# Row stores beside k-means, one-hots and token sums in its last segment, the cluster tables and layer 1's projection inside the attention phase

**Profiler page.** The page is one execution under the profiler, slowest core; times in us unless marked ns, Lnnn a source line. Parts: engine busy times, 40 slices in busy tenths (PEclk is TensorE's granted clock), DMA queues, the critical chain, the costliest instruction groups (busy, mean ns, idle before and its releaser), DMA issues. The chain is left out here.

```text
span 4809.8 us, 70200 instructions
## 1 busy us (share of the span) xinstructions
PE 3411.1 (71%) x26496; PEld 1782.0 (37%) x26516; DVE 3085.3 (64%) x5049; ACT 1827.2 (38%) x3468; POOL 25.5 (1%) x20
## 2 busy tenths in 40 slices
PE   4665895665895665895665793669669876987697
PEld 4554224553224553224554223312332232234223
DVE  5887765887765887764888664367248525833682
ACT  2332463332462332462332470137215521742272
POOL 0000000000000000000000000000000000000000
PEclk7776896776796776796776795879788976988697
DMA  1000101000101000101000100120010001100210
GB/s 55 0 0 0 43 15 45 0 0 0 43 15 45 0 0 0 43 15 45 0 0 0 43 15 0 35 74 24 5 58 25 15 5 68 29 1 5 68 29 5
DMA packets 83489, 104.74 MB, mean 22 GB/s; under 512 B 12112, under 2 KB 50384, under 8 KB 83280
## 3 DMA queue, kind: packets, MB, share of 16 engines
q1 hardware_dynamic: 75024, 88.36, 5.7%
q10 hardware_dynamic: 8256, 13.64, 0.9%
HBM read 45.35 MB, written 39.85 MB: 18 GB/s over the span
## 5 line engine op out<-in xcount | busy, mean ns | idle before, releaser
L283 PE MATMUL ps<-wt,ohp 128*128 128x100 bf16 x8448 | 638.4, 256 | 303.5 <-ACT wt L429 294.7
L724 DVE TENSOR_REDUCE shift_cols_again<-ps 128x1 bf16<-128x1024 f32 x512 | 606.9, 1222 | 219.7 <-PE ps L654 219.5
L724 DVE TENSOR_REDUCE shift_cols<-ps 128x1 bf16<-128x1024 f32 x512 | 606.7, 1222 | 185.6 <-PE ps L654 185.5
L283 PEld LDWEIGHTS ps<-wt,ohp 128*128 128x128 bf16 x8448 | 586.6, 126 | 326.5 <-issue 277.1
L717 ACT ACTIVATE probs<-ps 128x512 f32<-128x512 f32 x1024 | 543.7, 599 | 385.8 <-PE ps L672 384.4
L717 ACT ACTIVATE probs_again<-ps 128x512 f32<-128x512 f32 x1024 | 543.8, 598 | 317.2 <-PE ps L672 315.8
L654 PE MATMUL ps<-ka_again,qa_again 72*128 72x512 bf16 x1024 | 344.0, 423 | 143.8 <-DMA qa_again<-oht 128.2
L654 PE MATMUL ps<-ka,qa 103*128 103x512 bf16 x1024 | 343.4, 423 | 74.6 <-DMA qa<-oht 47.9
L672 PE MATMUL ps<-qa_again,ka_again 104*128 104x512 bf16 x1024 | 349.0, 389 | 12.7 <-ACT probs_again L717 9.3
L341 DVE TENSOR_TENSOR_SCAN prefix<-restart,dist 128x400 f32<-128x400 f32 x352 | 349.1, 992 | 12.1
L672 PE MATMUL ps<-qa,ka 104*128 104x512 bf16 x1024 | 347.6, 388 | 10.0 <-ACT probs L717 9.3
(11 more groups left out here) (301 smaller groups left out, 3621.3 us busy)
## 6 DMA issues: line engine op xcount, KB each, us to landing
split_rows<-q_parts SPq DMA_DIRECT2D x12, 768.0 KB, 5.2
split_rows<-k_parts SPq DMA_DIRECT2D x12, 768.0 KB, 8.5
qa<-split_rows SPq DMA_DIRECT2D x64, 144.0 KB
split_rows<-q_parts_again SPq DMA_DIRECT2D x12, 768.0 KB, 5.2
split_rows<-k_parts_again SPq DMA_DIRECT2D x12, 768.0 KB, 5.2
qa_again<-split_rows SPq DMA_DIRECT2D x64, 144.0 KB
ka<-split_rows ACTq DMA_DIRECT2D x32, 144.0 KB
ka<-split_rows SPq DMA_DIRECT2D x32, 144.0 KB
```

Of the source, the lines that this page charges most:

```text
L283: last = nc.tensor.matmul(out[:, half, at:at + HQ], ohp[:, hf * LANES + 2 * a + u, st * P:(st + 1) * P], flat(wt[:, hf, part * LANES + 2 * ...
L724: nc.vector.tensor_reduce(m["shift_cols"][:, st % 2, 4 * i + t:4 * i + t + 1], at(("max", n)), AX.X, ALU.max, negate=True).then_inc(s["max ...
```

**Old kernel.**

| what | value |
|---|---|
| time before, median of 3 | 4801.44 us (4800.48 to 4821.64) |
| profiled execution | 4811.47 us, span 4809.8 us |
| TensorE matmul busy | 3411.1 us (71%) |
| VectorE busy | 3085.3 us (64%) |
| ScalarE busy | 1827.2 us (38%) |
| GpSimd busy | 25.5 us (1%) |

**Task.**

```python
oh = labels[..., None] == arange(C)
cnt = oh.sum(2)
centroids = einsum('bhsc,bhsd->bhcd', oh, q) / maximum(cnt, 1)[..., None]
cs = softmax(einsum('bhcd,bhkd->bhck', centroids, k) * scale)
top_vals, top_idx = top_k(cs, 32); mass = top_vals.sum(-1)
# of each token: softmax over its own scores at its cluster's 32 keys, times mass,
# the cluster's cs at the other keys; then times v, and W_o
```

**Modification.** The rows of q are stored once instead of three times and are read with a broadcast; the row stores of layer 0 move from the projection into the k-means phase. In k-means the term of an empty cluster is made by GpSimd (three operations), and the table's three parts are the upper halves of float32 words instead of casts. The last segment makes one-hots duo by duo and TensorE sums tokens behind them. `cluster_tables` becomes a part of the attention phase: row loads are issued at its start, the reciprocal is taken of 32 columns instead of 512, and the last group's value sums and table stand in rounds 1 and 2 of the attention. `project1` becomes a part of layer 1's attention: keys first, in column halves, casts on ScalarE and subtractions on VectorE, with stores behind each part; `qa` and `ka` have no one-hot and bias rows in layer 1.

```diff
         @block.sync
         def _(sp):
             sp.dma_start(xtok[:], x_dram[bass.ds(b, 1), :, :].rearrange("o (t p) d -> p (o t) d", p=P)).then_inc(s["loaded"], 16)
-            sp.wait_ge(s["q_split"], 4)
-            for other in range(PARTS):
-                sp.dma_start(m["rows"][0, :, other].rearrange("a r s -> r a s"), m["q_parts"][:]).then_inc(s["rows_kept"], 16)
-            sp.wait_ge(s["k_split"], 4)
-            for other in range(PARTS):
-                sp.dma_start(m["rows"][1, other].rearrange("b r s -> r b s"), m["k_parts"][:]).then_inc(s["rows_kept"], 16)
-            sp.wait_ge(s["rows_kept"], 16 * 2 * PARTS)
...
+        @block.sync
+        def _(sp):
+            for part in range(PARTS):
+                sp.dma_start(m["q_rows"][:, part].rearrange("h d s -> h d s"), m["q_parts"][:, part, :]).then_inc(s["rows_kept"], 16)
+            for other in range(PARTS):
+                sp.dma_start(m["k_rows"][:, other].rearrange("u r s -> r u s"), m["k_parts"][:]).then_inc(s["rows_kept"], 16)
+            sp.wait_ge(s["rows_kept"], 16 * 2 * PARTS)
+
...
+            def token_sums(d):
+                pe.wait_ge(s["oh_ready"], d + 1)
+                for t in (2 * d, 2 * d + 1):
+                    nc.tensor.matmul(ps[:, 3584:4096], m["onesb"][:], flat(oh[:, t]), start=(t == 0), stop=(t == TILES - 1))
+                    for part in range(3):
+                        nc.tensor.matmul(ps[:, 3072:3584], m["qs"][:, part, t, :], flat(oh[:, t]),
+                                         start=(t == 0 and part == 0), stop=(t == TILES - 1 and part == 2))
...
                 assign(hf, seg, 2)
+                if final:
+                    token_sums(0)
                 if not final:
                     update(hf, seg, 0)
                 if not (first or final):
                     spread(1 - hf, seg + 2)
                 assign(hf, seg, 3)
+                if final:
+                    token_sums(1)
+                    token_sums(2)
+                    token_sums(3)
                 if not final:
                     update(hf, seg, 1)
...
-                step(nc.vector.tensor_scalar(t[:, 0], sd[:, 1], 1.0, None, ALU.max))
+                step(nc.vector.tensor_scalar(t[:, 0], sd[:, 1], 1.0, None, ALU.max), s["counts_ready"])
                 step(nc.vector.reciprocal(t[:, 1], t[:, 0]))
 
                 step(nc.vector.tensor_tensor(m["q_hi"][:], sd[:, 0], t[:, 1], ALU.mult))
                 step(nc.vector.tensor_tensor(t[:, 2], m["q_hi"][:], t[:, 0], ALU.mult))
-                step(nc.vector.tensor_tensor(t[:, 3], sd[:, 0], t[:, 2], ALU.subtract))
+                dve.wait_ge(s["kept_sum"], KEPT_STEPS * nth)
+                step(nc.vector.tensor_tensor(t[:, 3], m["kept_sum"][:, 2], t[:, 2], ALU.subtract))
                 step(nc.vector.tensor_tensor(t[:, 4], t[:, 3], t[:, 1], ALU.mult))
-                step(nc.vector.tensor_tensor(t[:, 5], m["q_hi"][:], t[:, 4], ALU.add))
-
-                step(nc.vector.scalar_tensor_tensor(out=t[:, 6], in0=sd[:, 1], scalar=0.0, in1=cent[:, u, :], op0=ALU.is_equal, op1=ALU.mult))
-                step(nc.vector.tensor_tensor(cent[:, u, :], t[:, 5], t[:, 6], ALU.add))
+                step(nc.vector.tensor_tensor(cent[:, u, :], m["q_hi"][:], t[:, 4], ALU.add))
                 step(by_groups(u), s["cent_ready"])
...
-                term, two, lane_sum, rest, parts = m["term"], m["two"], m["lane_sum"], m["rest"], m["parts"]
+                term, two, words = m["term"], m["two"], m["words"]
                 step(nc.vector.tensor_tensor(two[:], term[:, 0:PER_LANE:2], term[:, 1:PER_LANE:2], ALU.add))
-                step(nc.vector.tensor_tensor(lane_sum[:], two[:, 0], two[:, 1], ALU.add))
                 if not (isinstance(nth, int) and nth == 1):
                     dve.wait_ge(s["table_ready"], QUADS * (nth - 1))
-                step(nc.vector.tensor_copy(parts[:, 0], lane_sum[:]))
-                step(nc.vector.tensor_tensor(rest[:], lane_sum[:], parts[:, 0], ALU.subtract))
-                step(nc.vector.tensor_copy(parts[:, 1], rest[:]))
-                step(nc.vector.tensor_tensor(parts[:, 2], rest[:], parts[:, 1], ALU.subtract), s["parts_ready"])
+                step(nc.vector.tensor_tensor(words[:, 0], two[:, 0], two[:, 1], ALU.add))
+                step(nc.vector.tensor_tensor(words[:, 1], words[:, 0], high_half(words[:, 0:1])[:, 0], ALU.subtract))
+                step(nc.vector.tensor_tensor(words[:, 2], words[:, 1], high_half(words[:, 1:2])[:, 0], ALU.subtract), s["parts_ready"])
+
+            def one_hot(d):
+                dve.wait_ge(s["steps_ready"], (2 * KM_ITERS + 1) * DUOS + d + 1)
+                if d == 0:
+                    dve.wait_ge(s["oh_zeroed"], 1)
+                for t in (2 * d, 2 * d + 1):
+                    mine = oh[:, t].rearrange("p (g i) c -> p g i c", g=QUADS)
+                    theirs = step1[:, t].rearrange("p u h c -> p (u h) c").rearrange("p (i g) c -> p g i c", g=QUADS)
+                    nc.vector.tensor_copy(mine[:, :, :, 0:1], theirs[:, :, :, 0:1]).then_inc(s["first_cluster"], 1)
+                    nc.vector.tensor_tensor(mine[:, :, :, 1:CLUSTERS], theirs[:, :, :, 1:CLUSTERS], theirs[:, :, :, 0:CLUSTERS - 1],
+                                            ALU.subtract).then_inc(s["first_cluster"], 1)
+                dve.wait_ge(s["first_cluster"], 4 * (d + 1))
+                dve.sem_inc(s["oh_ready"], 1)
 
             def segment(hf, seg, first=False, final=False):
...
+            def keep(u, nth):
+                pool.wait_ge(s["counts_ready"], nth)
+                nc.gpsimd.tensor_tensor(kept[:, 0], t[:, 0], sd[:, 1], ALU.subtract).then_inc(s["kept_sum"], 1)
+                pool.wait_ge(s["kept_sum"], KEPT_STEPS * (nth - 1) + 1)
+                nc.gpsimd.tensor_tensor(kept[:, 1], kept[:, 0], cent[:, u, :], ALU.mult).then_inc(s["kept_sum"], 1)
+                pool.wait_ge(s["kept_sum"], KEPT_STEPS * (nth - 1) + 2)
+                nc.gpsimd.tensor_tensor(kept[:, 2], sd[:, 0], kept[:, 1], ALU.add).then_inc(s["kept_sum"], 1)
+
+            with nc.gpsimd.Fori(0, KM_ITERS) as it:
+                keep(0, it * 2 + 1)
+                keep(1, it * 2 + 2)
...
+def q_source(m, qa, g, i, c):
+
+    kept = m["q_rows"][QUADS * i + g].rearrange("a d s -> (a d) s")[:, c * SEQ // 2:(c + 1) * SEQ // 2]
+    return qa[0:SPLIT_ROWS, g % 2, c, i, :], kept.unsqueeze(0).broadcast_to([PARTS, PARTS * DK, SEQ // 2])
+
+
+def k_source(m, ka, g, i):
+
+    head = DK * (QUADS * i + g)
+    return ka[0:SPLIT_ROWS, g % 2, i, :], m["k_rows"][:, :, head:head + DK, :].rearrange("u v d s -> (u v) d s")
...
+            if masked:
+                for g in range(2):
+                    for i in range(QUADS):
+                        for c in range(2):
+                            sp.dma_start(*q_source(m, qa, g, i, c)).then_inc(s[("even", "odd")[g] + str(i)], 16)
+                        sp.dma_start(*k_source(m, ka, g, i)).then_inc(s[("even", "odd")[g] + str(i)], 16)
+                for g in range(2):
+                    sp.wait_ge(s["oht_ready"], g + 1)
+                    for i in range(QUADS):
+                        sp.dma_start(qa[SPLIT_ROWS:ROWS - 1, g, :, i, :], oht[CPAD * i:CPAD * i + CPAD - 1, g, :].rearrange("p (c q) -> p c q", c=2)).then_inc(s[("even", "odd")[g] + str(i)], 16)
+                for g in range(2):
+                    sp.wait_ge(s["bias_ready"], g + 1)
+                    for i in range(QUADS):
+                        sp.dma_start(ka[SPLIT_ROWS:ROWS, g, i, :], bias[CPAD * i:CPAD * (i + 1), g, :]).then_inc(s[("even", "odd")[g] + str(i)], 16)
+            if not masked:
+                sp.dma_start(ka[SEEN:SEEN + 1], m["onesb"][0:64, :]).then_inc(s["k_kept"], 16)
+                for part, (ready, count) in enumerate(((s["high_ready"], 2), (s["mid_ready"], 2), (s["low_ready"], 2))):
+                    sp.wait_ge(ready, count)
+                    for other in range(PARTS):
+                        sp.dma_start(m["k_rows"][part, other], m["k_parts"][:, part, :]).then_inc(s["k_kept"], 16)
+                sp.wait_ge(s["k_kept"], 16 * (1 + PARTS * PARTS))
+                for g in range(2):
+                    for i in range(QUADS):
+                        sp.dma_start(*k_source(m, ka, g, i)).then_inc(s[("even", "odd")[g] + str(i)], 16)
...
+            if masked:
+                cent_scores(0)
+                for g in range(QUADS - 1):
+                    cent_scores(g + 1)
+                    if g == 0:
+                        pe.wait_ge(s["oht_ready"], QUADS)
+                    turn_kept(g)
+                    sum_values(g)
+                turn_kept(QUADS - 1)
+                pe.wait_ge(s["base_read"], QUADS - 1)
...
                 if r < ROUNDS:
                     find(2 * r + 1)
+                if masked and r == 1:
+                    sum_values(QUADS - 1)
             values(ROUNDS - 1)
...
+                high(0)
+                high(1)
+                mid(0)
```

(170 more changed lines are left out.)

272 lines of the change are left out of this document (80 added, 192 removed).

**Predicted.** The prediction took serial stretches between phases and, in k-means, VectorE's chain as the bound. Layer 0's 43 us an image (172 for four) plus layer 1's 64 made 236 us saved: 4565 us, range 4500 to 4650.

**After the run.** The kernel now needs 4.4% less time.

The kernel after takes 4592.86 us (median of 4 runs, 4585.07 to 4606.34) where the kernel before takes 4811.28 us (4800.48 to 4821.64): a ratio of 0.9557, with a 95% interval of 0.9533 to 0.958. It is 218 us faster; 236 had been predicted.

What follows compares the result with a forecast made beforehand.

Steps and rivals of the forecast that it cites:

- Row stores beside k-means: Layer 0, before k-means: storing rows beside k-means cuts 9.28 us of idle VectorE to about 1.5, 8 us saved per image.
- k-means: Layer 0: each of 20 segments loses two centroid steps and two casts, counted at 0.85 us, 17 us per image.
- Sums and one-hots: Layer 0, behind k-means: sums inside the last segment remove most of a 10.21 us wait, finer one-hots cost some: 7 us.
- Start of layer 0's attention: First maxima follow the last kept pass and its transposes: 16 us, less about 5 for sums and table, 11 us per image.
- Layer 1: TensorE's 28.79 us wait for rows falls to about 13: 16 us per image, 64 us for four images.
- the attention's rounds stay as they are: Attention: its own rounds were claimed to stay unchanged; no size was given.
- The strongest way to slower: k-means: GpSimd's three chained steps take 2.127 us each, costing 448 us, time about 5010 us; chance of slower 0.03.

**Why the prediction was right in its total, and wrong on layer 1.**

**The main cause.** Of the 217 us by which the profiled span fell, 203 are layer 0's: its serial stretches shrank. About 80 us of them are a shorter chain in k-means, the rest is waiting between phases that went away. With k-means' old centroid update and old table put back alone the kernel took 4672.44 us instead of 4592.86, so that loop is worth 80 us. The other large pieces are read from the traces, as means over the four images: the row stores that no longer end the projection (8.5 us), the token sums and centroids behind k-means (10 us: 12.1 less the 1.9 that one-hots add to the last segment), and the start of the attention (15.7 us). Four times these make 137 us, of which a new wait, below, takes 12 back.

**Row stores beside k-means: right.** The forecast was that k-means would start 8 us an image earlier; it was 8.5, and in the second image the wait ahead of its first pass fell from 9.28 to 1.29 us. No run puts the stores back alone; in the trace before, they are issued up to 778.3 us, VectorE's projection ends at 777.8, and k-means starts at 787.1.

**k-means: mechanism right, sizes off in both directions.** The forecast counted 0.85 us for each of 20 segments of an image; it is 0.97 (15.04 to 14.08). Each of its two halves was mis-sized. Two centroid steps were counted at 0.44 us and gave 0.29: with the whole centroid update back on VectorE a segment took 14.37 us. GpSimd's three passes of 228, 231 and 272 ns with their hops take longer than the VectorE passes beside them, and from the count to the pass that needs them it takes 1.25 us instead of 1.01. Two casts were counted at 0.49 and gave 0.69: with the old table back too, a segment grew from 14.37 to 15.06 us. The table's own stretch on VectorE explains 0.53 of it (1.79 to 1.26 us); no run takes the rest apart.

**Sums and one-hots: right, too small.** 7 us an image were forecast, 10 measured. The token sums, now inside the last segment, trail the last one-hot by 2 us, and the reciprocal spans 32 columns instead of 512.

**Start of layer 0's attention: near in size, for the wrong part.** The forecast was that the first maxima would follow the last kept pass at once, 16 us, less 5 for the last group's sums and table squeezed into the first rounds. Measured are 15.7 us to the first exponential, less 3.1 us that later steps lost. But the move of the last group beside the first maxima is hardly part of it: with that work alone put back in front, the way from the last kept pass to the first row of shifts grew from 27.1 to 28.4 us only; before the change it was 42.4. Squeezed in, that work holds up the maxima almost as long. What paid is the rest of the change there: loads that are issued at the phase's start, and no barrier between tables and attention; no run separates these two.

The 3.1 us are a new wait, which the forecast had not. TensorE needs a row of shifts (the maxima of a step, 4 KB) for the next step's scores, and its DMA is issued behind twenty loads of the next group instead of sixteen. The list of waits of the kernel after has it (who waits, for whom, us in total, times, longest):

```profile
PE ps L645 <- DMA qa<-shift_rows: 11.1, 8, 1.9
```

Its timeline, second image of layer 0:

```profile
1204.92 2.08 SPq L570 DMA_DIRECT2D ka<-bias  x1
1208.45 0.53 SPq L599 DMA_DIRECT2D qa<-shift_rows  x1
...
1213.14 0.38 PE L645 MATMUL ps<-qa,ka 104*128 104x512 bf16 x1 [1.40 <-DMA qa<-shift_rows]
```

The last load is issued 3.5 us ahead of the shift row, which then lands after as much as 5.0 us where 1.7 is usual; before, 7 us lay between (1308.96 to 1316.02), and over all four images TensorE waited once, 0.4 us. No run takes the additional loads away.

**Layer 1: wrong, and this is the step that failed.** 16 us an image had been forecast, 64 in all; 18.2 came. The start of the image misses 3 us an image (12.8 instead of 16), the attention's rounds lost 6.6, the phases behind them 1.5.

First, TensorE's wait for the stored and reloaded rows was to fall from 28.8 to 13 us and fell to 18.9. Behind the last value projection VectorE needs 9.3 us more for q's parts, and then the round trip to DRAM costs 9.5 (4.5 for the store, 5.0 for the load). The forecast gave neither a price of its own, only 13 us for both.

Second, the forecast said that the attention's rounds stay as they are. In layer 1 they did not: the change also cut the score matmuls from 104 to 73 rows, and with 73 rows the granted clock fell from 1.00 to 0.51 (2.4 to 1.2 GHz) after waits of 1.14 us that had done nothing before. That made steps of up to 27.4 us out of 24.12 and cost 27 us over the four images. It is shown from both sides: with 104 rows again, 31 of them zeros, every step from the second to the sixth took 24.12 us and the kernel 4572.21 us; with 73 rows put into the kernel before, and nothing else, steps of 27.3 us appeared and the time rose from 4803.64 to 4843.58 us.

A chance moment does not explain it. In the six kernels that were run with 73 rows, the granted clock fell between the second and the eighth row of shifts in 23 of 24 images of layer 1, though the first row came at six different moments, from 2962 to 3188 us; in the two with 104 rows it fell in none of 8. Which steps are struck changes from trace to trace, and with it the length of layer 1's rounds: the seven steps of an image took between 170.9 and 188.5 us with 73 rows, and between 169.0 and 170.7 with 104.

The Trainium skill says in "TensorE: Matmul & The Clock Gate", section "Part 1: The HAM clock gate", that a monitor of the engine's activity gates its clock between these two levels. The trace agrees on the levels, with 1.00 and 0.51 in stretches of 4 us.

That the total came out near is luck: layer 0 gave 31 us more than forecast (203 for 172) and layer 1 46 less (18 for 64).

**The strongest way to slower** (each GpSimd step as long as a pass over 1024 columns, 2.127 us) did not come: a pass over 25 columns took 228 to 272 ns on average.

**What to carry to other kernels.**

Where phases end in barriers, look first at what the barrier waits for: here a store moved beside the next phase's work was worth 8.5 us an image, and loads issued at a phase's start, with one barrier less, 14 us. When a step is handed to an idle engine, count its hops against the passes that remain beside it. And when a tile is trimmed, look at the granted clock of the stretch afterwards: here steps of the attention took 24.12 us with 104 rows as with 73 where the clock stayed up, and the unused rows kept it up.

**What the runs showed of the hardware that was not expected.**

- The granted clock behind a short wait of TensorE went with the number of rows of the matmuls around it, even where the additional rows were all zeros: 1.00 with 104 rows, 0.51 with 73, for the same 512 columns and the same wait of 1.14 us. Which waits are struck differed from image to image and from run to run; what decides it stays open, and no other number of rows was run.
- With 104 rows it took a longer wait. In layer 0's rounds of the five variants of the kernel after and of the kernel after itself, the waits of 1 us and more for a row of shifts number 48: behind the three of 1.93, 1.95 and 2.01 us the granted clock fell, behind the 45 of 1.09 to 1.89 us it did not.
- The phases behind layer 1's attention took 88 us an image before, 89.5 after, and 85 with 104 rows in layer 1's score matmuls; no run takes this apart.
- VectorE's pass that makes the first quotient, with two inputs and beside GpSimd's second pass, grew from 190 to 214 ns, and took 190 again with nothing on GpSimd. The next pass, with two inputs too and all of it beside GpSimd's third, kept its 185 ns. The groups by line of the kernel after, 600 to 1160 us (busy us, mean ns, idle before), have

```profile
L454 POOL TENSOR_TENSOR kept_sum<-sd,kept_sum 128x25 f32<-128x25 f32 x20 | 5.4, 272 | 1.6
...
L379 DVE TENSOR_TENSOR q_hi<-sd,small 128x25 f16<-128x25 f32 x20 | 4.3, 214 | 0.7
```

The Trainium skill, "GPSIMD Engine Reference", section "1. Specifications", says that GpSimd shares its SBUF interfaces with VectorE, with contention for VectorE instructions that have two inputs in SBUF; the trace agrees for one of the two passes, by 24 ns, and shows none for the other.
